# Diagonal blocks of a Mamba scan: read by DMA from zeroed DRAM blocks instead of multiplied out on chip

## The diff under test

Three DRAM blocks, one per pair of states, are filled with zeros once at the start. In each unit twelve transfers (three pairs, two states, two halves of the partitions) write B from `bcrows` to the diagonals of these blocks, four bytes at a time, 256 values in each. When all twelve have landed, a block of 256 KB is loaded into `dg`. The transpose of B, the copy of it and GpSimd's products are gone. All the new transfers are issued by SyncE, between those for C and B.

```diff
+        blocks = nc.dram_tensor("blocks", (len(PAIRS), P * 8 * HQ + HQ), F32, kind="Internal").ap()
...
-                    def turn_b(m):
-
-                        pe.wait_ge(s_crow, m + 1)
...
-                        for kt in range(4):
-                            i = pe.transpose(pb[:, kt * P:(kt + 1) * P], by_fours(crow[m % 2][:, :])[:, kt, :], ident[:, :])
-                        i.then_inc(s_turned, 1)
...
-                        pe.wait_ge(s_dg, k + 1)
+                        pe.wait_ge(s_dg[k % DGS], block_count(k))
...
-                        act.activation(bt[m % 2][:, :, :], view(pb, 4, P)[:, :, 0:NS], ACT.Identity).then_inc(s_turnk, 1)
...
+                    v.memset(dg[0][:, :, :, :], 0.0)
...
-                        g.tensor_tensor(dg[k % DGS][:, :, :, :], eye2[:, :].unsqueeze(1).unsqueeze(1).broadcast_to([P, 2, 4, HQ]),
-                                        columns.unsqueeze(3).broadcast_to([P, 2, 4, HQ]), ALU.mult).then_inc(s_dg, 1)
...
+                    def zero_blocks():
+
+                        sy.wait_ge(s_eps, 1)
+                        for r in range(len(PAIRS)):
+                            sy.dma_start(blocks[r, 0:P * 8 * HQ].rearrange("(p f) -> p f", p=P),
+                                         dg[0][:, :, :, :].rearrange("p n k q -> p (n k q)")).then_inc(s_dout, 16)
+
+                    def diagonals_out(k):
+
+                        m, own, r = k // len(PAIRS), PAIRS[k % len(PAIRS)], k % len(PAIRS)
+                        sy.wait_ge(s_cout, 16 * (m + 1))
+                        if m == 0:
+                            sy.wait_ge(s_dout, 16 * len(PAIRS))
+                        else:
+                            sy.wait_ge(s_dg[(k - len(PAIRS)) % DGS], block_count(k - len(PAIRS)))
+                        for i, n in enumerate(own):
+                            for half in range(2):
+                                first = half * HQ * 8 * HQ
+                                diagonal = blocks[r, first:first + HQ * (8 * HQ + 1)].rearrange("(p f) -> p f", p=HQ)
+                                sy.dma_start(diagonal[:, i * 4 * HQ:(i + 1) * 4 * HQ].rearrange("p (k q) -> p k q", q=HQ)[:, :, 0:1],
+                                             bcrows[m][n, half * 4 * HQ:(half + 1) * 4 * HQ].rearrange("(p k) -> p k", k=4).unsqueeze(2),
+                                             allow_slow_non_contiguous=True).then_inc(s_dout, 16)
+
+                    def diagonals_in(k):
+
+                        r = k % len(PAIRS)
+                        sy.wait_ge(s_dout, 16 * len(PAIRS) * (1 + 4 * (k // len(PAIRS) + 1)))
+                        if k >= DGS:
+                            sy.wait_ge(s_pin, 2 * (k - DGS) + 2)
+                        sy.dma_start(dg[k % DGS][:, :, :, :].rearrange("p n k q -> p (n k q)"),
+                                     blocks[r, 0:P * 8 * HQ].rearrange("(p f) -> p f", p=P)).then_inc(s_dg[k % DGS], 16)
...
+                    zero_blocks()
                     rows_out(0)
+                    for i in range(len(PAIRS)):
+                        diagonals_out(i)
                     b_in(0, 0)
                     c_in(0)
+                    diagonals_in(0)
                     for m in range(UNITS):
...
                         c_in(4 * m + 1)
-                        b_in(m, 1)
+                        if len(BY_G) > BG:
+                            b_in(m, 1)
+                        if m == 0:
+                            for i in range(1, len(PAIRS)):
+                                diagonals_in(i)
+                        else:
+                            unit_diagonals_in(m, 13, NS)
                         c_in(4 * m + 2)
                         if m + 1 < UNITS:
                             rows_out(m + 1)
                             b_in(m + 1, 0)
+                            for i in range(len(PAIRS)):
+                                diagonals_out((m + 1) * len(PAIRS) + i)
                         c_in(4 * m + 3)
                         if m + 1 < UNITS:
+                            unit_diagonals_in(m + 1, 0, 9)
                             c_in(4 * m + 4)
+                            unit_diagonals_in(m + 1, 9, 13)
```

More of the change, by code:

```diff
@@ L214, in layer0_mamba @@
             s_b, s_db, s_gdb = sem("b_spread"), sem("inflow_by_vector"), sem("inflow_by_gpsimd")
-            s_pin, s_dg = sem("inflow_by_tensor"), sem("b_diagonals_made")
-            s_turned, s_turnk = sem("b_and_dtu_turned"), sem("b_and_dtu_kept")
+            s_pin = sem("inflow_by_tensor")
+            s_dout = sem("diagonals_out")
+            s_dg = [sem(f"diagonals_in{i}") for i in range(DGS)]
+            s_turned, s_turnk = sem("dtu_turned"), sem("dtu_kept")
             s_crow, s_cout = sem("bc_rows_kept"), sem("bc_rows_out")
@@ L248, in layer0_mamba @@
                 dtut = sb(k, "dtut", [P, 4, DI])
-                bt = [sb(k, f"bt{i}", [P, 4, NS]) for i in range(2)]
                 dg = [sb(k, f"dg{i}", [P, 2, 4, HQ]) for i in range(DGS)]
-                eye2 = sb(k, "eye2", [P, HQ])
                 st = sb(k, "st", [P, 2, NS, HF])
@@ L366, in before, with turned_count, block_count @@
                     return s // NS * len(by) + sum(n < s % NS for n in by)
-                BT_AT, DD_AT = 5, (10, 11)
-                def turned_count(m, part):
-                    return 3 * m + part + 1
+                DD_AT = (10, 11)
+                def turned_count(m, h):
+                    return HF * m + h + 1
+                def block_count(k):
+                    return 16 * (k // DGS + 1)
                 def by_fours(t):
@@ L464, in spread_b @@
                             pe.wait_ge(s_db, made(BY_V, s) - 1)
-                        pe.wait_ge(s_turnk, min(turned_count(m, 2) + (1 if n - 2 > BT_AT else 0), turned_count(UNITS - 1, 2)))
+                        pe.wait_ge(s_turnk, turned_count(m, HF - 1))
                         pe.matmul(pb[:, :], sel[:, n:n + 1].broadcast_to([P, P]), crow[m % 2][:, :], start=True, stop=True).then_inc(s_b, 1)
-                    def turn_b(m):
-                        pe.wait_ge(s_crow, m + 1)
-                        if m >= 1:
-                            pe.wait_ge(s_db, before(BY_V, NS * (m - 1) + BT_AT + 1))
-                            pe.wait_ge(s_turnk, turned_count(m - 1, 2))
-                        for kt in range(4):
-                            i = pe.transpose(pb[:, kt * P:(kt + 1) * P], by_fours(crow[m % 2][:, :])[:, kt, :], ident[:, :])
-                        i.then_inc(s_turned, 1)
                     def turn_dtu(m, h):
@@ L482, in turn_dtu @@
                             pe.wait_ge(s_db, len(BY_V) * m)
-                        pe.wait_ge(s_turnk, turned_count(m, h))
+                        if HF * m + h >= 1:
+                            pe.wait_ge(s_turnk, HF * m + h)
                         for kt in range(4):
@@ L491, in inflow @@
                         i = turn["flow", k, h, 0]
-                        pe.wait_ge(s_turnk, turned_count(m, 1 + h))
-                        pe.wait_ge(s_dg, k + 1)
+                        pe.wait_ge(s_turnk, turned_count(m, h))
+                        pe.wait_ge(s_dg[k % DGS], block_count(k))
                         if i >= SLOTS:
@@ L553, in mamba_tensor @@
                     pe.wait_ge(s_xv, 2)
-                    pe.wait_ge(s_small, 96)
-                    turn_b(0)
+                    pe.wait_ge(s_small, 80)
                     pe.wait_ge(s_slot, slot_count(turn["relu", 0, HF - 1]))
@@ L580, in mamba_tensor @@
                             inflow(s + 1)
-                        if m + 1 < UNITS:
-                            if n == BT_AT:
-                                turn_b(m + 1)
                         prep(m + 1, n)
@@ L709, in decays @@
                                                scale=wd[m % 2][:, W_A + h * NS + n:W_A + h * NS + n + 1]).then_inc(s_slot, 1)
[L711 to L715, removed]
-                        act.activation(bt[m % 2][:, :, :], view(pb, 4, P)[:, :, 0:NS], ACT.Identity).then_inc(s_turnk, 1)
                     def keep_dtu(m, h):
-                        act.wait_ge(s_turned, turned_count(m, 1 + h))
+                        act.wait_ge(s_turned, turned_count(m, h))
                         act.activation(dtut[:, :, h * P:(h + 1) * P], view(pb, 4, P), ACT.Identity).then_inc(s_turnk, 1)
@@ L762, in mamba_scalar @@
                     roots(range(0, 4), 1)
-                    act.wait_ge(s_small, 96)
+                    act.wait_ge(s_small, 80)
                     keep_turned(0)
@@ L784, in mamba_scalar @@
                     keep_pre(1, 0)
-                    keep_b(0)
                     decays(0)
@@ L792, in mamba_scalar @@
                             decays(s + 1)
-                        if s % NS == BT_AT + 1 and s // NS + 1 < UNITS:
-                            keep_b(s // NS + 1)
                         if s % NS < HF:
@@ L966, in mamba_vector @@
                     rows(2)
-                    v.wait_ge(s_small, 96)
```

(19 more changed lines are left out.)

## The program it belongs to

```python
def _mamba(x, in_w, conv_w, conv_b, xproj_w, dt_w, dt_b, A_log, D, out_w):
    u, z = jnp.split(x @ in_w.T, 2, axis=-1)             # d_inner = 256
    u = silu(causal_conv(u, conv_w) + conv_b)             # 4 taps
    dbc = u @ xproj_w.T
    dt = softplus(dbc[..., :64] @ dt_w.T + dt_b)
    Bm, Cm = dbc[..., 64:80], dbc[..., 80:]               # d_state = 16
    A = -jnp.exp(A_log)
    dA = jnp.exp(dt[..., None] * A)
    dBu = (dt * u)[..., None] * Bm[:, :, None, :]
    def step(h, inp):
        dA_t, dBu_t, C_t = inp
        h = dA_t * h + dBu_t
        return h, jnp.einsum('bdn,bn->bd', h, C_t)
    ...                                                   # scan over 2048 tokens
    y = ys.swapaxes(0, 1) + u * D
    return y * silu(z) @ out_w.T

xn = _layernorm(x, ln_g, ln_b)
out = x + _mamba(xn, forward) + _mamba(xn[:, ::-1], backward)[:, ::-1]
```

## Where the time went without the edit

| | busy us | share of the span |
|---|---|---|
| TensorE (PE) | 1291.6 | 91% |
| GpSimd (POOL) | 1061.4 | 75% |
| VectorE (DVE) | 1159.2 | 82% |
| ScalarE (ACT) | 951.7 | 67% |
| SyncE's DMA queue, share of 16 engines | | 24.4% |

### Profiler output for the unedited kernel

One profiled execution on the slowest core, in us unless ns is written; L12 is line 12 of the kernel. 1 busy time (PEld: TensorE's weight loads), 2 busy tenths in 40 slices (PEclk: granted clock), 3 DMA queues, 4 the chain that ended last, 5 costly groups with the idle time before them and its releaser, 6 DMA issues.

```text
span 1417.8 us, 26168 instructions
## 1 busy us (share of the span) xinstructions
PE 1291.6 (91%) x9310; PEld 956.5 (67%) x9310; DVE 1159.2 (82%) x1877; ACT 951.7 (67%) x1730; POOL 1061.4 (75%) x668
## 2 busy tenths in 40 slices
PE   6799999999999999999999787998998999998995
PEld 3566766666666666666766564668997666666993
DVE  6899999999999999999999994324335788977775
ACT  6988977887887897888788773224554555453443
POOL 2899999999999999999999980622334456565673
PEclk9999999999999999999999998999999999999998
DMA  6123322333322332333232215131215100002223
GB/s 201 66 103 118 114 87 109 114 116 116 113 84 108 118 114 79 118 114 110 99 127 98 105 60 209 45 92 44 84 55 189 51 2 2 2 18 57 85 92 104
DMA packets 53871, 132.03 MB, mean 93 GB/s; under 512 B 8368, under 2 KB 33456, under 8 KB 44032
## 3 DMA queue, kind: packets, MB, share of 16 engines
q1 hardware_dynamic: 48976, 120.56, 24.4%
q0 software_dynamic: 4768, 9.81, 2.1%
HBM read 117.40 MB, written 18.56 MB: 96 GB/s over the span
## 4 chain that ended last, share of the span: by engine, by line
PE 57%; DVE 22%; ACT 9%; issue 7%; DMA 2%; POOL 1%; SPq 1%; DVEq 0%; POOLq 0%; ACTq 0%
DVE hh L893 11%; PE py L520 7%; PE pa L499 6%; PE pq L397 4%; PE pb L466 3%; DVE hh L883 3%; PE bank L1504 2%; PE bank L1514 2%; PE bank L1500 2%; PE pr L1958 2%; DVE hh L864 2%; PE pq L439 2%; ACT pa L708 2%; PE pr L2161 2%; PE pr L1972 2%
## 5 line engine op out<-in xcount | busy, mean ns | idle before, releaser
L1041 POOL TENSOR_TENSOR hc<-hh,cs 128x1024 f32<-128x1024 f32 x256 | 598.5, 2367 | 25.2 <-DVE hh L883 23.0
L520 PE MATMUL py<-ident,hc 128*128 128x128 f32 x2048 | 270.4, 276 | 27.7 <-ACT yt L728 22.7
L520 PEld LDWEIGHTS py<-ident,hc 128*128 128x128 f32 x2048 | 233.2, 142 | 88.6 <-issue 37.3
L893 DVE TENSOR_TENSOR_SCAN hh<-pa,st,hh 128x512 f32<-128x512 f32 x240 | 289.1, 1263 | 1.6 <-ACT pa L708 0.8
L708 ACT ACTIVATE pa<-dt,w 128x512 f32<-128x512 f32 x320 | 212.3, 684 | 61.7 <-DVE hh L893 57.4
L883 DVE TENSOR_TENSOR_SCAN hh<-da,st,pa 128x512 f32<-128x512 f32 x144 | 175.7, 1261 | 4.7 <-ACT da L703 4.7
L466 PE MATMUL pb<-crow,sel 128*128 128x512 f32 x224 | 121.5, 624 | 18.3 <-DVE hh L864 18.1
L499 PEld LDWEIGHTS pa<-dg,dtut 64*128 64x128 f32 x1536 | 95.0, 188 | 63.0 <-issue 59.3
L864 DVE TENSOR_TENSOR hh<-dtu,pb 128x1024 f32<-128x1024 f32 x112 | 134.5, 1201 | 0.2
L499 PE MATMUL pa<-dg,dtut 64*128 64x128 f32 x1536 | 112.6, 285 | 18.5 <-DVE hh L893 14.0
L703 ACT ACTIVATE da<-dt,w 128x512 f32<-128x512 f32 x192 | 127.0, 712 | 0.0
(11 more groups left out here) (343 smaller groups left out, 2855.8 us busy)
## 6 DMA issues: line engine op xcount, KB each, us to landing
cs<-bcrows SPq DMA_DIRECT2D x64, 1024.0 KB, 4.8
bs<-bcrows SPq DMA_DIRECT2D x48, 256.0 KB, 3.6
xsorted<-in_pads SPq DMA_DIRECT2D x13, 387.0 KB, 5.4
rot<-in_rot SPq DMA_DIRECT2D x4, 1024.0 KB, 5.0
wx<-in_l_w SPq DMA_DIRECT2D x4, 1024.0 KB, 11.2
ysort<-ytoken SPq DMA_DIRECT2D x14, 256.0 KB, 4.7
wx<-in_l_w SPq DMA_DIRECT2D x1, 3072.0 KB, 11.2
wx<-in_l_w SPq DMA_DIRECT2D x1, 2304.0 KB, 17.5
```

Source lines behind the costliest of these rows:

```text
L520: i = pe.matmul(py[:, h * CH + kt * P:h * CH + (kt + 1) * P], hc[s % HCS][:, h, t], ident[:, :], is_transpose=True, start=n == 0 and kt == ...
L893: v.tensor_tensor_scan(hh[s % HHS][:, h, :], pa[i % SLOTS][:, :], hh[s % HHS][:, h, :], 0.0 if first else st[:, m % 2, n, h:h + 1], ALU.mu ...
L1041: g.tensor_tensor(hc[s % HCS][:, :, :], hh[s % HHS][:, :, :], cs[j % 2][:, s % CG, :].unsqueeze(1).broadcast_to([P, HF, CH]), ALU.mult).th ...
```

## On the chip

About level: a run takes 0.28% more time than it did.

The changed kernel takes 1425.79 us (median of 27 runs, 1424.06 to 1429.78) against 1421.79 us of the kernel before (27 runs beside it): ratio 1.0028, 95% interval 1.0022 to 1.0034. It is 4 us slower, a small difference but clear of the spread. The profiled execution took 1425.44 us, its span 1423.5 us.

What follows compares the result with a forecast made beforehand. The prediction took VectorE's idle time, some 22 us over the scan, to bound the gain. It summed 1422.4 - 5 (won in the middle) + 6 (lost at the start) = 1423 us, range 1410 to 1442.

Steps and rivals of the forecast that it cites:

- What is taken from GpSimd and TensorE is worth at most VectorE's idle time: Middle of the scan: the gain cannot exceed VectorE's idle time, 19.3 us there or some 22 us over the whole scan.
- Five microseconds won in the middle: Middle of the scan: about a quarter of VectorE's idle time comes back, 5 us.
- Five to six microseconds lost at the start: Start of the kernel: B rows land late behind twelve transfers, so the first diagonal block comes 5 to 6 us late.
- How the transfers delay the loads: Sync queue at the start: twelve transfers at 1 us push the B load from 27 to 39, landing at about 43.
- The slow side: Each of 15 units: four-byte writes last over 30 us, C rows come some 5 us late, about 1500 us; slower 0.32.

## Afterwards

### Why the prediction was right

**What is taken from GpSimd and TensorE is worth at most VectorE's idle time: right.** The prediction said this of the long middle of the scan, where VectorE is busy 680.68 of 700 us, so that VectorE sets the pace. GpSimd's work there fell by 41 us, its waiting for VectorE's scans rose by the same 41 us (15.2 to 56.4), and VectorE's busy time did not move (680.68 to 681.20). Fifteen units took 752.3 us before and 752.1 after. With no block made or moved at all for fifteen of the sixteen units (their B left out in six states), they took 752.3 us again. With two of VectorE's seven products a unit cut short (the inflow of two states left out), they took 734.8 us, and the kernel 1407.73 instead of 1425.79. So a cut on VectorE pays, and these cuts on GpSimd and TensorE do not, although GpSimd's 683.69 us were more than VectorE's.

**Five microseconds won in the middle: wrong in size.** The prediction gave the change a quarter of VectorE's 22 us of idle time. It got 0.2 us. VectorE's idle time has almost nothing to do with blocks. Its waits between 100 and 800 us (us in total, times, longest) before the change:

```profile
DVE dt L846 <- issue: 10.3, 13, 1.0
DVE hh L883 <- ACT da L703: 5.5, 13, 0.6
DVE hh L893 <- ACT pa L708: 1.9, 6, 0.5
DVE hh L883 <- POOL hc L1041: 0.6, 1, 0.6
```

and after it:

```profile
DVE dt L828 <- issue: 10.3, 13, 1.0
DVE hh L865 <- ACT da L695: 5.6, 13, 0.6
DVE hh L875 <- ACT pa L700: 1.7, 6, 0.4
DVE hh L865 <- POOL hc L1013: 0.4, 1, 0.4
```

By these lines 0.6 us went into waiting for GpSimd and none into waiting for TensorE; they were there to be read before the change. The prediction laid part of the idle time to VectorE's own previous result. The line marked "issue", for which the profile names no releaser, looks like that, but in the timeline of the kernel before it is ScalarE too: the product of L846 reads `pa`, and in the units looked at it starts 0.1 us after ScalarE has written it.

```profile
434.63 1.11 ACT L656 ACTIVATE pa<-rx 128x512 f32<-128x512 f32 x2
435.83 1.22 DVE L846 SCALAR_TENSOR_TENSOR dt<-dt,pa 128x1024 f32<-128x1024 f32 x1 [0.90 <-issue]
```

So nearly all that VectorE could have got back stood behind ScalarE, which had itself waited 3.42 us for a projection of TensorE just ahead of this. Those waits of ScalarE come to 48.6 us before and after, so the change left them alone; what an earlier ScalarE would be worth was not tested. Had the term been zero, the sum would have been 1428 us, a little above what was measured.

**Five to six microseconds lost at the start: right but for a microsecond, and this is the main cause of the 4 us.** In the first unit the loads of the B rows stand behind the twelve transfers of four-byte writes in SyncE's queue. They go out at 35.46 us instead of 27.01, and GpSimd waits 5.12 us for them; its first product starts at 41.95 instead of 37.08, 4.9 us late, and the last unit is still 4.6 us late. Of the 4.9 us, 0.6 are not in the prediction's sum: the rows themselves went out later, beside the zero fill. With nothing changed but the order, the B and C loads first and the same transfers behind them, the kernel took 1421.02 us, level with before (0.9992, interval 0.9983 to 1.0). With the first unit's blocks made on chip and fifteen units fed from DRAM it took 1420.44 us, level as well, though its profiled execution had 3 us less behind the scan, where nothing was changed. The reordering shows it most cleanly: the same work, the same granted clock over whole runs (0.9815 and 0.981 in the median), 4.8 us less than the changed kernel.

**How the transfers delay the loads: not as priced, but close.** The prediction counted 1 us for each of the twelve and B landing at 43 us; they took 0.65 us each, and B landed at 41.8. They hold the queue by being issued: while they went out, from 28 to 34 us, the 16 DMA engines were 9 to 20% busy. The Trainium skill ("DMA: Bandwidth & Descriptors", Specifications) gives 512 B as the least transfer for line rate and says that below it the DMA engine reads, modifies and writes. The trace agrees on the rate: from 27.0 to 35.4 us the writes took 15% of the DMA engines' time for 4 GB/s, where the loads from 40 to 42 us moved 390 GB/s with all of it. That low rate did not set the time here: 256 writes of four bytes landed 2.6 us after they were issued in the median, a 256 KB load of B 3.7 us. Whether reading, modifying and writing is the reason no run shows.

**The slow side did not come.** The prediction feared that twelve transfers could last over 30 us and make C rows late in each unit. In a unit in the middle they took 8.73 us to issue, and the queue still waited 11.3 us at a time for GpSimd to free the C buffers (10.9 before).

**The time.** 1423 us was forecast and 1425.79 measured, inside the range of 1410 to 1442 and within half a per cent of before. The forecast had 5 us won and 6 lost; the profiles show 0.2 won and 4.8 lost. That the sum came within 3 us is in part luck, as the loss put too high made up for some of the gain put too high.

### What to carry to other kernels

When several engines read nine tenths busy, look at which of them ends the others' waits, and at what its own few idle microseconds wait for, in the timeline where the list of waits names nobody. Here the work taken from GpSimd became GpSimd's waiting. What the change added to a queue was harmless where the queue waits for buffers, and showed at the start, where the first loads that the scan needs stand behind it: put those first. A lag that arises ahead of a stage with a saturated engine can last to its end: 4.8 us at the first unit were 4.6 at the last.

### What had not been expected

**The start has a second delay, and TensorE's clock makes it larger.** The zero fill of 768 KB runs beside the inputs: from 16 to 20 us the DMA engines were 91% busy in the changed kernel and 17% before. Without it, the first unit's rows go out at 25.37 us (before) and 25.56 us (no later blocks made); with it at 26.00 us in the changed kernel, at 26.83 with VectorE's products cut, and at 28.22 and 28.29 us where the B loads were moved ahead and where the first unit's blocks were made on chip. The later ones go with the granted clock, in the column ahead of the DMA share. In the changed kernel:

```profile
24.00:26.00 2.00, 2.00 (x6) 0.65 (x4) 2.00 (x7) 1.01 (x3) 0.00 (x0) 1.00 0.00 0
```

and where the B loads were moved ahead:

```profile
24.00:26.00 2.00, 2.00 (x4) 0.95 (x4) 2.00 (x8) 0.46 (x2) 0.00 (x0) 0.50 0.00 0
```

TensorE had nothing to do for 2.98 us before 22.90 us there, waiting for VectorE's normalized rows (VectorE was busy for 2.0 us between 16 and 20 us, 3.0 before the change); it then ran at 1.2 GHz, and its projection of the B and C rows took 3.62 us against 1.88 in the changed kernel. There the wait was 2.61 us and the clock stayed at 2.4 GHz; before it was 1.79 us. Of four profiled executions with the zero fill, each of another kernel, three show such a drop between 20 and 30 us; of two without it (the kernel before, and the one that makes no later blocks) none does. That the zero fill brings the drop about is not shown by so few, and what it costs in the median was not measured by itself.

**The late start costs some clock as well.** In the changed kernel TensorE stands idle from 40 to 46 us, the granted clock is 0.54 from 42 to 46 us, 0.50 from 46 to 50 and 0.74 from 50 to 55, and its first sixteen block products take 2.08 us. Before, it falls too, but only to 0.57 from 42 to 46 us; the first sixteen take 1.66 us there, the next 1.16. Over whole runs the granted clock was 0.979 to 0.983 in the changed kernel and 0.980 to 0.987 in the kernel before (29 runs beside the experiments). There the 13 runs at 0.983 and below took 1423.4 us in the median, the 16 others 1421.0. Against the former the changed kernel is 2.4 us slower, so up to 1.6 of the 4 us may go with the clock; how much of that the late start brings about was not measured by itself.
